# Group by group in the first attention: transposes, copies and products with values taken in turn

## The diff under test

The work on a group stays as it is: the same instructions, the same shapes, the same banks. Their order on TensorE and on VectorE changes. On TensorE the transposes of group `n` are followed by the products of group `n - 2` (`LAG = 2`). The products now wait for their own group's copy alone, and the heads of a batch come in the order of their groups. On VectorE four groups' maxima come first (`AHEAD = 4`), and then the copy of group `n` and the maxima of group `n + 4` in turn. The output of batch 0 is placed behind the copy of group 6 and has a wait of its own for the exponentials.

```diff
-            for b in range(B):
-                for j in range(4):
-                    n = 4 * b + j
-                    pe.wait_ge(exp_done, n + 1)
-                    for m in range(HG):
-                        last = pe.transpose(bk[n][:, m * P:(m + 1) * P], S[:, b, j, m, :], ident)
-                    last.then_inc(tr_mm, 1)
-            for b in range(B):
-                pe.wait_ge(tr_cp, 4 * b + 4)
-                for h in range(A_H):
-                    j, m = h % 4, h // 4
+            def turn(n):
+                b, j = n // 4, n % 4
+                pe.wait_ge(exp_done, n + 1)
+                for m in range(HG):
+                    last = pe.transpose(bk[n][:, m * P:(m + 1) * P], S[:, b, j, m, :], ident)
+                last.then_inc(tr_mm, 1)
+
+            def values(n):
+
+                b, j = n // 4, n % 4
+                pe.wait_ge(tr_cp, n + 1)
+                for m in range(HG):
+                    h = 4 * m + j
                     last = pe.matmul(bk[4 * b][:, h * A_HD:(h + 1) * A_HD], PT[:, b, j, m, :],
                                      v[:, b, h * A_HD:(h + 1) * A_HD], start=True, stop=True)
-                last.then_inc(pv_mm, 1)
+                if j == 3:
+                    last.then_inc(pv_mm, 1)
+
+            LAG = 2
+            for n in range(4 * B):
+                turn(n)
+                if n >= LAG:
+                    values(n - LAG)
+            for n in range(4 * B - LAG, 4 * B):
+                values(n)
...
+            def output(b):
+                dve.wait_ge(exp_done, 4 * b + 4)
                 dve.reciprocal(rec[:, b], sums[:, b]).then_inc(rec_done, 1)
...
+            AHEAD = 4
+            for n in range(AHEAD):
+                maxima(n)
+            for n in range(4 * B):
+                turned(n)
+                if n + AHEAD < 4 * B:
+                    maxima(n + AHEAD)
+                if n == 6:
+                    output(0)
+            output(1)
```

More of the change, by code:

```diff
@@ L354, in _, with maxima, turned @@
             causal = cst[:, C_CAUSAL:C_CAUSAL + P].unsqueeze(1).to_broadcast([P, 4, P])
[L355 to L367, removed]
+            def maxima(n):
+                b, j = n // 4, n % 4
+                dve.wait_ge(sc_mm, n + 1)
+                dve.scalar_tensor_tensor(S[:, b, j], bk[n].rearrange("p (m k) -> p m k", m=4), A_HD ** -0.5, causal,
+                                         ALU.mult, ALU.add).then_inc(sc_masked, 1)
+                dve.wait_ge(sc_masked, n + 1)
+                dve.tensor_reduce(nmax[:, b, j, :], S[:, b, j], AX, ALU.max, negate=True).then_inc(nmax_done, 1)
+            def turned(n):
+                b, j = n // 4, n % 4
+                dve.wait_ge(tr_mm, n + 1)
+                dve.tensor_copy(PT[:, b, j].rearrange("p m q -> p (m q)"), bk[n]).then_inc(tr_cp, 1)
+            def output(b):
+                dve.wait_ge(exp_done, 4 * b + 4)
                 dve.reciprocal(rec[:, b], sums[:, b]).then_inc(rec_done, 1)
```

## The computation

```python
qp = q @ Wq.T
kv = latent_kv @ Wkv_expand.T
k, v = jnp.split(kv, 2, axis=-1)
qh = qp.reshape(b, sq, NH, HD).transpose(0, 2, 1, 3)      # NH = 16 heads of HD = 16
...
scores = jnp.einsum('bhqd,bhkd->bhqk', qh, kh) * inv_sqrt_d
scores = jnp.where(causal, scores, jnp.finfo(scores.dtype).min)
attn = jax.nn.softmax(scores, axis=-1)
out = jnp.einsum('bhqk,bhkd->bhqd', attn, vh)
out = out.transpose(0, 2, 1, 3).reshape(b, sq, H)
return out @ Wout.T
```

## The kernel as it stood

| | us |
|---|---|
| median of 3 runs (lowest, highest) | 925.09 (924.69, 925.75) |
| the profiled execution's own time | 920.74 |
| its span, first to last instruction | 918.9 |
| TensorE busy in it | 777.5 (85%) |
| VectorE busy | 502.7 (55%) |
| ScalarE busy | 386.4 (42%) |
| mean granted TensorE clock | 0.911 of full |

### Profiler output for the unedited kernel

The page is one execution under the profiler, slowest core; times in us unless marked ns, Lnnn a source line. Parts: engine busy times, 40 slices in busy tenths (PEclk is TensorE's granted clock), DMA queues, the critical chain, the costliest instruction groups (busy, mean ns, idle before and its releaser), DMA issues. The chain is left out here.

```text
span 918.9 us, 13827 instructions
## 1 busy us (share of the span) xinstructions
PE 777.5 (85%) x5048; PEld 607.5 (66%) x5048; DVE 502.7 (55%) x1202; ACT 386.4 (42%) x999; POOL 188.8 (21%) x376
## 2 busy tenths in 40 slices
PE   5766538999999998972379999999999969995998
PEld 4654328899899898861246667766767747774655
DVE  1626817769769764336535555566666325544562
ACT  1504664555555554425124555555555312322220
POOL 1014883147437444000000000000000000000000
PEclk9657768999999999985669999999999989998899
DMA  6005111732221311000195121111210052000000
GB/s 225 1 1 213 47 30 42 252 102 58 65 87 42 81 41 41 19 23 0 72 220 153 20 39 20 25 33 21 37 23 9 7 197 85 1 1 0 1 1 11
DMA packets 49122, 53.94 MB, mean 59 GB/s; under 512 B 33856, under 2 KB 38976, under 8 KB 47808
## 3 DMA queue, kind: packets, MB, share of 16 engines
q1 hardware_dynamic: 47776, 50.95, 18.2%
q0 software_dynamic: 1280, 2.12, 2.2%
HBM read 51.69 MB, written 1.36 MB: 58 GB/s over the span
## 5 line engine op out<-in xcount | busy, mean ns | idle before, releaser
L1533 ACT COPY d_Pt<-bank 128x512 f32<-128x512 f32 x96 | 51.6, 588 | 105.5 <-PE bank L1456 105.5
L1608 DVE TENSOR_REDUCE d_nm<-scores 128x1 f32<-128x1024 f32 x64 | 75.4, 1219 | 20.1 <-PE scores L1449 20.1
L1010 DVE SCALAR_TENSOR_TENSOR b_yc<-b_cpad,b_slab,b_yc 128x256 f32<-128x256 f32 x192 | 79.3, 484 | 0.0
L1545 ACT ACTIVATE d_Pr<-scores,d_negm 128x1024 f32<-128x1024 f32 x64 | 70.7, 1109 | 17.3 <-DVE d_negm L1611 17.3
L1456 PEld LDWEIGHTS bank<-cst,d_Pr 128*128 128x128 f32 x512 | 56.2, 141 | 29.1 <-issue 24.7
L1456 PE MATMUL bank<-cst,d_Pr 128*128 128x128 f32 x512 | 69.2, 278 | 0.4 <-DVE d_Pt L1585 0.4
L1449 PE MATMUL scores<-d_KM,d_Q 64*128 64x512 f32 x256 | 65.4, 630 | 2.0 <-ACT d_Q L1524 2.0
L647 PE MATMUL bank<-xnT,b_slab 128*128 128x256 f32 x256 | 62.4, 395 | 2.0 <-ACT b_cpad L870 2.0
L1469 PE MATMUL bank<-d_Pt,d_KV 128*64 128x128 f32 x1024 | 63.3, 277 | 0.0
L1469 PEld LDWEIGHTS bank<-d_Pt,d_KV 128*64 128x64 f32 x1024 | 55.6, 137 | 8.0 <-issue 6.1
L647 PEld LDWEIGHTS bank<-xnT,b_slab 128*128 128x128 f32 x256 | 49.6, 200 | 9.3 <-issue 2.6
(11 more groups left out here) (326 smaller groups left out, 1621.2 us busy)
## 6 DMA issues: line engine op xcount, KB each, us to landing
b_slab<-in_b_slab SPq DMA_DIRECT2D x16, 520.0 KB, 4.4
b_wz<-in_b_wz SPq DMA_DIRECT2D x16, 256.0 KB, 3.0
b_wo<-in_b_wo SPq DMA_DIRECT2D x16, 256.0 KB, 4.2
d_w<-in_d_w SPq DMA_DIRECT2D x16, 224.0 KB, 2.5
b_DT<-b_cs SPq DMA_DIRECT2D x2, 1536.0 KB, 10.3
f_w<-in_f_w SPq DMA_DIRECT2D x3, 896.0 KB, 10.7
c_w<-in_c_w SPq DMA_DIRECT2D x2, 1024.0 KB, 6.1
d_wo<-in_d_wo SPq DMA_DIRECT2D x1, 2048.0 KB, 8.1
```

Source lines behind the costliest of these rows:

```text
L1010: last = dve.scalar_tensor_tensor(yc[x][:, ch], src, tap, yc[x][:, ch], ALU.mult, ALU.add)
L1533: act.copy(Pt[g][:].rearrange("p j q -> p (j q)"), TP[g % 2]).then_inc(pt_cp[g % 2], 1)
L1545: act.activation(Pr[b][:, keys], scores[:, 2 * k:2 * k + 2, :].rearrange("p g k -> p (g k)"), ACT.Exp, bias=negm[:, b:b + 1], accum_out=su ...
L1608: last = dve.tensor_reduce(nm2[:, b, k:k + 1], scores[:, 2 * k:2 * k + 2, :].rearrange("p g k -> p (g k)"), AX, ALU.max, negate=True)
```

## On the chip

Change in run time: -1.2%.

The changed kernel took 914.68 us, the median of four runs (912.17 to 916.84); the kernel before, in the same timing, 925.42. The ratio is 0.9875, with a 95% interval from 0.9834 to 0.9917. It is faster, by 7.7 to 15.4 us. The forecast of 6.1 us had the direction and the place right and was too small.

What follows compares the result with a forecast made beforehand. ScalarE bounds the first attention before 37 us, then TensorE with 3.1 us of waiting. The new end, 30.09 + 18.23 + 0.16 = 48.48 against 54.62, saves 6.1 us: 925.1 - 6.1 = 919.0 us, range 914.0 to 921.5.

Steps and rivals of the forecast that it cites:

- The path: First attention, from 30 us: TensorE is slowest of three engines and never waits for a copy; 18.23 us of groups.
- Exponentials later by 0.8 us, hidden: ScalarE ends at about 37.6 us instead of 36.8, covered because TensorE reaches the last transposes only at 42.3.
- Products 0 at 7.14 us behind the first mask: First group of products with values on TensorE starts at 30.09 us, 0.91 us behind the transposes of group 2.
- The group of both at 2.62 us: TensorE's cost for one group's products, 1.71 us, plus one group's transposes, 0.91 us, at the low clock.
- Rival B: TensorE's new stream: each of ten changes of kind costs about 0.4 us, 4 us in all; 923 us, chance 0.06.
- The clock: TensorE's granted clock in the first attention stays at 0.50 through the new stream of transposes and products.
- A: First attention: TensorE's clock stays or comes up, VectorE bounds, 14.8 us and about 1.6 saved: 908.7 us; chance 0.12.
- half form: First attention: the clock rises only halfway, giving 912 to 917 us; its chance is included in A's 0.12.
- Why it stays low afterwards: TensorE's new stream mixes dense products and sparse transposes, both seen at 0.50, so it should stay at 0.50.
- The difference taken over to the median: Whole kernel: the 6.1 us gain of the profiled execution is subtracted from the median, 925.1 to 919.0 us.
- C: Second part, 67 to 105 us: shifted dense stretches meet the low clock, about 9 us more, 928 us; chance 0.03.
- D: First attention: an overlooked wait, such as late copies to TensorE, prevents the overlap; 925 us, chance 0.03.

Runs made afterwards that it cites:

- The wide kernel: Changed kernel with each group's products in its own bank and output made by group; products stream 128 columns, not 16: 906.43 us, ratio 0.9823.

## Looking back

### Why the prediction was right or wrong

- *The path.* Right. From 30 us on TensorE is the slowest of three engines, no copy holds it, and VectorE's old wait for batch 0 is gone. The added wait and the output's new place cost nothing.
- *Exponentials later by 0.8 us, hidden.* Right: 0.8 us, under a cover of 42.03 - 38.24 = 3.8 us, where I had 4.7.
- *Products 0 at 7.14 us behind the first mask.* Right: 30.65 - 23.52 = 7.13.
- *The group of both at 2.62 us.* Mis-sized. It measured 2.46 us: 33.11 - 32.22 = 0.89 from transposes to products, where I had 0.91, and 32.22 - 30.65 = 1.57 from products to transposes, where I had 1.71. The transposes' first load starts 0.2 us ahead of them (32.01 against 32.22), beside the last product, so the overlap of the earlier trace rows exists in this direction too. Five groups make 5 x 0.165 = 0.8 us. Another 0.14 are a misreading: I added 0.16 for a last record that outlasts its spacing, but the 6.84 us of the earlier trace rows, from the first start to the last end, are 32 x 0.2135 with nothing over, and the 5.14 us of the last 24 records here are 24 x 0.2135 + 0.02. Together that is the 1.0 us by which the stretch was shorter than forecast. The 7.1 us lay in the bounds kept for this, 5.1 to 7.2, near their end. Rival B, which charged each change of kind, had the wrong sign.
- *The clock.* This is the step that failed. I took one moment of its fall, from one profile, as the kernel's, and the products as wholly at the low clock. In two of four profiles of the changed kernel the fall came behind the first two groups of products, worth 2.1 to 2.4 us more, 1.2 us on the mean of four. By the forecast's own sign, a clock above 0.50 between 32 and 48 us, these two profiles belong to A, in a half form: I had a clock that rises halfway, and here it stays up for part of the way. I gave A with its half forms 0.12, and this form is half of what was profiled. The trace of before had the fall 0.7 us ahead of the 30.09 at which I put the first products, so the change put products right beside it, and that could be seen; how far the moment moves from one execution to the next could not be seen in one profile.
- *Rival A's own time.* 908.7 us left out two groups: with a lag of two, products 5 and 6 stand ahead of products 7 behind the last transposes. The wide kernel, which is A's case, took 2.84 us for these three groups, and its stretch was 18.1 us where A's sum makes 16.85. The 1.6 us that A gave to the output product is near the 1.9 measured behind the stretch.
- *Why it stays low afterwards.* The argument from the earlier trace rows, that a mix of two streams which both stay at 0.50 stays there too, held in all four profiles, and rival A in full did not come about. The Trainium skill's "TensorE: Matmul & The Clock Gate", in "What's actually happening", speaks of how busy the engine has been. Taken as busy time that does not describe these runs: TensorE was as busy with the narrow products as with the wide, and only with the wide ones did the clock rise. The measurement decides.
- *The difference taken over to the median.* The four stretches are shorter than before's by 7.1, 7.4, 9.5 and 9.6 us, on the mean 8.4. Over all timings the 14 runs of the changed kernel have a mean of 915.1 us, the 51 of before 924.0: 9.0 us, to about 1.6 to either side. So of the 2.9 us that the forecast of 6.1 lacks, 1.0 is the group and its last record, 1.2 the clock, and the remaining 0.6 or 0.7 is within the noise. The first timing's 10.7 has 1.7 more, and its interval reaches down to 7.7. The rest of the kernel did not simply move forward as it stood: the fourth part was 1.8 us shorter, two of four profiles had the step of 4 to 5 us in the fifth, and where these come from is open. They are as large as what is explained here and partly offset each other, so that 9.0 lies so near to the stretch's 8.4 may be luck.
- *Rivals C and D.* Neither. The second part took 351.9 and 351.5 us before and 350.5, 351.7, 351.3 and 351.8 after, in the order of the table.

### What to carry to other kernels

Where two engines take turns, their orders are one change: either alone shortened the stretch by 1.0 and 2.2 us, both by 7.1 to 9.6. Before a forecast leans on a clock level, ask what the change puts beside the moment at which the level switches; one profile gives one such moment, and it moves by several microseconds between executions. Where products are spaced by their weight loads, streaming more columns through the same weights can be nearly free (0.1 us a group here), and here the clock was up with it.

### What the runs showed of the hardware

- Four float32 products with 128x128 weights follow each other at the pace of their loads at 1.2 GHz, with 16 columns as with 128: the eight loads span 1.83 us in both. Transposes behind them start 1.57 us after narrow products and 1.70 after wide ones. At 2.4 GHz the narrow group's records span 0.96 us and the wide one's 1.06 to 1.16.
- A stream that was busy without a gap from 29.75 to 48.06 us stayed at 0.50; the same stream with wide products was at 0.50 from 29.0 us and back at 1.00 by 32.4, and in the profile with five maxima ahead at 0.50 from 24.9 and back by 31.8.
- The clock's fall in the first attention came between 24.9 and 34.1 us in twelve profiles of kernels whose programs are the same up to the first transposes; in two more, both with wide products, it stayed at 1.00 up to 46 us.
- The fifth part took 100.3 to 102.3 us in ten profiles and 105.2 to 106.1 in four, with its first 40 us at a mean clock of 0.91 in the changed kernel's first and 0.76 in its second: this spreads the time of one and the same kernel.
